# Unit-matrix matmuls ahead of eleven units of a decoder layer

## The chip, the cores and the metric

The kernel runs on the eight cores of one Trainium2 chip, the same program on each with a batch share of its own. The cores exchange nothing. The metric is the device time in microseconds (us) of the slowest core.

## What is computed

One pre-norm decoder layer over x of shape (32, 100, 256): each step adds to x the result of a block on the normalised x.

```
x = x + attention(layernorm(x))             # 32 heads, 8 key/value heads, rope, causal, sinks
x = x + cross_attention(layernorm(x), ctx)  # 16 heads, causal over the first 100 rows of ctx
x = x + ffn(layernorm(x))                   # gate and up, silu, down; rows rounded to fp8 steps
return x
```

## The kernel before

Each core has four sequences of 100 rows, in two groups of two (g = 0 and 1). A group passes through layer norm (`ln`, `nrm`), the transposed input (`xT`), ten quads of query and key heads (`qk` 0 to 9), values (`v`), row maxima of the scores (`M`, turned by `mT`), scores (`S`), weighted values (`V`), the transposed outputs (`OT`), the projection (`Y`), the same for the cross attention (kind `c`), and the feed-forward part (`y`, `qT`, `G`, `U`, `h`, `tq`, `tT`, `D`). Weights are loaded by SyncE's queue (`wload`) and split into a high and a low half by ScalarE and VectorE (`wsplit`). A list written out by hand, `ORDER` (L62 to L126), holds all units of both groups in one sequence; every engine walks it and does its own part of each unit. So each engine's instructions run in that order, and engines wait for each other by semaphores alone.

TensorE's results go to five PSUM tiles: three wide ones and two narrow ones, each kind used in turn. `claim` (L329) is the wait for the tile's last reader, `drained` (L337) the wait for the reader of some other unit's tile. The units that the change touches all take narrow tiles. The tile of a unit was last used by the narrow unit two before it in the list:

- `qk` 2, 4, 5, 7 and 8 of group 0 take over from `qk` 0, `qk` 3, `v` 0, `qk` 6 and `v` 1; `qk` 0 and 3 of group 1 from `qk` 9 of group 0 and `v` 0 of group 1.
- the last `Y` takes over from `tT` 1 of group 0, then `tT` 0 of group 1 from that `Y`, `tT` 1 from `qT` 1, and `D` 1 from `D` 0.

A quad (L663 to L672) waits for its tile and for the split `xT`, in group 0 also for VectorE's low half of its weights (`lo_done`, written at L1119), and then issues 12 matmuls of 128x200 columns. ScalarE adds the bias (L851), VectorE multiplies by cosine and sine (L1209, L1210), GpSimd sums (L1000, L1001), ScalarE and VectorE split the sum again (L859, L365), and SyncE's queue writes it to memory and reads it back as `QA` and `KA`. Values are read by VectorE at L1217, row maxima taken at L1225.

At the end of group 1, `tT` (L746) turns the rounded rows, which VectorE writes at L1323; ScalarE copies them (L910, L911), and `D` (L753) multiplies them by the down weights. Between the two `tT` lie `qT` 1, `G` 1, `U` 1 (L743) and `D` 0. After the last `D`, VectorE scales and adds (L1329, L1332) and the output is stored.

Of the kernel before, what the change touches and what calls it, by code (L numbers as in the profile page):

```python
# [15 lines left out]
B, T, D = 32, 100, 256  # L16
# [29 lines left out]

POOL_SPLITS = frozenset((1, n) for n in range(QUADS)) | {(0, 0)}
FAST = ((1, 0), (1, 1))

QUAD_ORDER = [8, 9] + list(range(8))  # L50

# [81 lines left out]
def build(nc, io):  # L133
# [21 lines left out]
    with ExitStack() as ctx:  # L155
# [15 lines left out]
        wgT = sb("wgT", [P, CD, F], F16)  # L171
# [157 lines left out]
        def claim(at, *t):  # L329

            return free[slot_of[at[0], t]], before[at[0], t] + 1
# [15 lines left out]
        def tile(at, *t):  # L347
            return slot[slot_of[at[0], t]]
# [163 lines left out]
        def _(pe):  # L512
# [11 lines left out]
            def columns(b):  # L524
                return slice(b * T, (b + 1) * T)

            def scores_for_max(at, g, kind, b, j):

                t = ("M", kind, b, j)
                wait(pe, claim(at, *t))  # L530
                if kind == "a":
                    wait_at(pe, ka_ld, g, 96, 96)
                    wait_at(pe, qa_ld[j], g, 64, 64)
                    if g == 0:
                        pe.wait_ge(later_ld, 16 * len(later))
                        pe.wait_ge(zeroed, ZEROED)
                else:
                    wait(pe, drained(at, "xq", b))
                    wait_at(pe, xk_ld, g, 128, 128)
                    if g == 0:  # L540
                        pe.wait_ge(xqk_zero, 1)
                for k in range(2):
                    pe.matmul(tile(at, *t)[0:T, k, 0:4 * T], idb[0:T, :], maskM[:], start=True, stop=False)  # L543
                    if kind == "a":
                        for h in range(4):
                            head = 8 * j + 4 * k + h
                            ins = pe.matmul(tile(at, *t)[0:T, k, h * T:(h + 1) * T], QA[:, head, columns(b)],  # L547
                                            KA[:, head // 4, columns(b)], start=False, stop=(h == 3))
                    else:
                        ins = pe.matmul(tile(at, *t)[0:T, k, 0:4 * T].rearrange("p (h n) -> p h n", h=4), XQ[:, j, columns(b)],  # L550
                                        XK[:, 0, j, 4 * k:4 * k + 4, columns(b)], start=False, stop=True)
                ins.then_inc(full_sem(at, *t), 1)
# [42 lines left out]
            def outputs_to_columns(at, kind, b, j):  # L595
                t = ("OT", kind, b, j)
                n = 4 if kind == "a" else CD
                wait(pe, claim(at, *t),
                     drained(at, "V", kind, b, j if kind == "a" else 1))
                for c in range(n):  # L600
                    ins = pe.transpose(tile(at, *t)[:, 0, c * T:(c + 1) * T],
                                       ON[kind][:, j % 2, c * P:(c + 1) * P], id32[0:T, 0:T])
                ins.then_inc(full_sem(at, *t), 1)


            def project(at, kind, b):
                t = ("Y", kind, b, 0)
                n, w = (16, wo) if kind == "a" else (CD, wxo)
                if at[0] == 0 and b == 0:
                    pe.wait_ge(lo_done, split_done("wo" if kind == "a" else "wxo"))  # L610
                wait(pe, claim(at, *t), *(drained(at, "OT", kind, b, j) for j in range(4 if kind == "a" else 1)))
                for c in range(n):
                    ins = product(tile(at, *t)[0:T, 0, 0:D], lambda i: OT[kind][i][:, c, :], lambda i: w[i][:, c, :],
                                  HL, c == 0, c == n - 1)
                ins.then_inc(full_sem(at, *t), 1)

            def part(at, g, i, unit):
# [44 lines left out]
                    ins.then_inc(done, 1)  # L662
                elif what == "qk":  # L663
                    wait(pe, claim(at, *unit), drained(at, "xT", 1))
                    if g == 0:
                        pe.wait_ge(lo_done, split_at[unit[1]] + 1)
                    for h in range(2):
# [54 lines left out]
                elif what == "xv":  # L722
                    wait(pe, claim(at, *unit), drained(at, "ctxT"))
                    if g == 0:
                        pe.wait_ge(lo_done, split_done("wkv"))
                        pe.wait_ge(wkv_fixed, 1)
                    product(ps[0:T, 0, 0:D], lambda k: CT[:, columns(unit[1])], lambda k: wkv[k][:, D:2 * D],
                            ((0, 0), (0, 1))).then_inc(done, 1)
                elif what == "qT":
                    wait(pe, claim(at, *unit))  # L730
                    pe.wait_ge(q_rdy, job_at[g, ("y" if what == "qT" else "tq", unit[1])])
                    for c in range(CD):
                        ins = pe.transpose(ps[:].bitcast(F16)[:, 0, c * T:(c + 1) * T], yq[:, unit[1], c * P:(c + 1) * P],
                                           id16[0:T, 0:T])
                    ins.then_inc(done, 1)
                elif what in ("G", "U"):
                    w = wgT if what == "G" else wuT
                    wait(pe, claim(at, *unit), drained(at, "qT", unit[1]))
                    if g == 0:
                        wait(pe, drained(at, "turn rows", FC - 1))  # L740
                    for h in range(2):
                        for c in range(CD):
                            ins = pe.matmul(ps[0:T, h, 0:FH], qT[:, c, :], w[:, c, h * FH:(h + 1) * FH],  # L743
                                            start=(c == 0), stop=(c == CD - 1))
                    ins.then_inc(done, 1)
                elif what == "tT":  # L746
                    wait(pe, claim(at, *unit))
                    pe.wait_ge(q_rdy, job_at[g, ("y" if what == "qT" else "tq", unit[1])])
                    for c in range(FC):
                        k = P if c < FC - 1 else FL  # L750
                        ins = pe.transpose(ps[:].bitcast(F16)[0:k, 0, c * T:(c + 1) * T], tq[:, c * P:c * P + k], id16[0:T, 0:T])
                    ins.then_inc(done, 1)
                elif what == "D":  # L753
                    wait(pe, claim(at, *unit), drained(at, "tT", unit[1]))
                    if g == 0:
                        wait(pe, drained(at, "turn rows", FC + CD - 1))
                    for c in range(FC):
                        k = P if c < FC - 1 else FL
                        ins = pe.matmul(ps[0:T, 0, 0:D], tT[0:k, c, :], wdT[0:k, c, :], start=(c == 0), stop=(c == FC - 1))
                    ins.then_inc(done, 1)  # L760
# [652 lines left out]
```

## Time and profile before

| | us |
|---|---|
| median of three runs | 256.64 |
| the three runs | 251.57, 256.64, 270.29 |
| the profiled execution | 251.15 |
| its span, slowest core of the eight (core 5) | 248.8 |
| spans of the other cores | 247.2 to 248.6 |

Of the page's span TensorE's matmuls are busy for 72%, VectorE for 77%, ScalarE 42%, GpSimd 49%. The chain that ended last is 47% VectorE and 24% TensorE. A row of a timeline gives the start in us from the span's first instruction, how long it took, the engine, the line, the operation, out<-in with the shapes, and in brackets how long the engine had been idle and what released it. A matmul's record is longer than the distance to the next one, since matmuls are pipelined; where a stream runs, the distance between two starts is what one costs.

A window's row gives its ends, its length, the busy us of PE (TensorE's matmuls), PEld (its weight loads), DVE (VectorE), ACT (ScalarE) and POOL (GpSimd) with their counts, TensorE's granted clock (1.00 is 2.4 GHz, 0.50 is 1.2 GHz), the DMA share and GB/s.

### The profile page before, as it was taken

How to read it: one execution, taken by the hardware profiler on the slowest of the kernel's cores; microseconds unless marked ns; L12 is line 12 of the kernel's file. 1: busy time of each engine (PE TensorE's matmuls, PEld its weight loads, DVE VectorE, ACT ScalarE, POOL GpSimd, SP SyncE). 2: the span in 40 equal slices, each digit the busy share in tenths (PEclk: the TensorE clock that was granted, in tenths of full speed). 3: DMA queues.
4: the chain of work that ended last, by engine and by line, in shares of the span. 5: the costliest groups of instructions: out<-in, count | busy, mean ns of one | idle time of the engine just before them, and what ended most of it. 6: DMA issues, size and time to landing. Idle time of an engine off the chain costs nothing.

```text
span 248.4 us, 4746 instructions; the slowest of 8 cores (247.2 to 248.8 us)
## 1 busy us (share of the span) xinstructions
PE 179.4 (72%) x1692; PEld 152.1 (61%) x1692; DVE 192.0 (77%) x437; ACT 104.0 (42%) x236; POOL 121.4 (49%) x125
## 2 busy tenths in 40 slices
PE   0065745647367999899987999999999897760703
PEld 0052624636356889698866879999988776740401
DVE  0396897798989698989989788662699798989581
ACT  3114564435246497846133555371342234442211
POOL 3146567793987987879860062514130334403000
PEclk9999599799889999999999999999999999995555
DMA  5965855545764157783401021000100000000000
GB/s 103 236 231 150 273 164 148 145 124 129 166 181 109 57 129 197 214 178 98 91 9 35 4 61 40 26 1 3 25 11 1 5 0 6 16 0 16 0 16 16
DMA packets 24416, 21.20 MB, mean 85 GB/s; under 512 B 16370, under 2 KB 20314, under 8 KB 24394
## 3 DMA queue, kind: packets, MB, share of 16 engines
q1 hardware_dynamic: 23850, 19.47, 29.6%
q0 software_dynamic: 544, 1.44, 2.4%
q8 instruction: 13, 0.21, 0.4%
q14 instruction: 9, 0.07, 0.1%
HBM read 15.88 MB, written 4.51 MB: 82 GB/s over the span
## 4 chain that ended last, share of the span: by engine, by line
DVE 47%; PE 24%; issue 13%; POOL 7%; ACT 5%; DMA 2%; SPq 1%; DVEq 0%; ACTq 0%; POOLq 0%
PE slot L590 7%; PE slot L519 3%; DVE rope L1210 3%; DVE row_max_a L1225 3%; POOL rope_sums L1000 3%; DVE rope L1209 2%; DVE attn_out L1263 2%; PE slot L571 2%; PE slot L563 2%; DVE attn_outT_lo L1097 2%; DVE wo_lo L1119 2%; DVE row_max_c L1225 2%; DVE ffn_rows L1079 2%; PE slot L743 2%; DMA maskT_m<-neg_max_a 2%
## 5 line engine op out<-in xcount | busy, mean ns | idle before, releaser
L519 PE MATMUL slot<-xT_hi,wqk_hi 128*128 128x200 f16 x80 | 22.5, 282 | 19.8 <-DVE wqk_lo L1119 7.9
L1000 POOL TENSOR_TENSOR rope_sums<-rope 128x200 f32<-128x200 f32 x20 | 21.6, 1078 | 13.8 <-DVE rope L1210 13.2
L970 POOL TENSOR_TENSOR ffn_rows<-ffn_rows 128x512 f32<-128x512 f32 (+2 forms) x8 | 11.6, 1450 | 34.1 <-DVE ffn_rows L1079 34.1
L590 PE MATMUL slot<-V,probs 100*100 100x68 f32 x256 | 25.0, 251 | 0.0
L590 PEld LDWEIGHTS slot<-V,probs 100*100 100x100 f32 x256 | 24.1, 168 | 0.9 <-issue 0.3
L519 PEld LDWEIGHTS slot<-xT_hi,wqk_hi 128*128 128x128 f16 x80 | 8.7, 109 | 22.7 <-issue 12.5
L519 PE MATMUL slot<-xT_lo,wqk_hi 128*128 128x200 f16 x80 | 22.5, 282 | 0.0
L519 PE MATMUL slot<-xT_hi,wqk_lo 128*128 128x200 f16 x80 | 22.5, 281 | 0.0
L987 POOL TENSOR_TENSOR rstd<-var_eps,half 100x1 f32<-100x1 f32 (+1 forms) x10 | 6.4, 636 | 25.7 <-DVE var_eps L1158 25.7
L872 ACT ACTIVATE probs<-slot 100x800 f32<-100x800 f32 x16 | 13.3, 834 | 11.5 <-PE slot L567 11.5
L543 PE MATMUL slot<-maskM,idb 100*100 100x400 bf16 x48 | 16.9, 352 | 1.4 <-issue 0.5
L519 PE MATMUL slot<-wo_hi,attn_outT_hi 128*100 128x256 f16 x64 | 17.5, 273 | 0.5 <-DVE wo_lo L1119 0.5
L859 ACT ACTIVATE split<-rope_sums 128x400 f16<-128x400 f32 x20 | 10.6, 532 | 17.0 <-POOL rope_sums L1001 13.5
L851 ACT ACTIVATE rope<-slot,bqk 128x200 f32<-128x200 f32 x40 | 14.7, 421 | 6.9 <-PE slot L519 6.7
L519 PE MATMUL slot<-wo_hi,attn_outT_lo 128*100 128x256 f16 x64 | 17.4, 273 | 0.0
L519 PE MATMUL slot<-wo_lo,attn_outT_hi 128*100 128x256 f16 x64 | 17.4, 272 | 0.0
L1225 DVE TENSOR_REDUCE row_max_a<-slot 100x8 f32<-100x800 f32 x16 | 16.2, 1026 | 0.5 <-PE slot L547 0.4
L661 PE MATMUL slot<-id,XN 100*128 100x100 f32 x16 | 3.0, 296 | 16.7 <-DVE XN L1166 15.3
L1210 DVE TENSOR_TENSOR rope<-rope,sinT 128x400 f32<-128x400 f32 x20 | 14.8, 740 | 0.0
L590 PE MATMUL slot<-XV,xprobs 100*100 100x68 f32 x128 | 12.6, 252 | 1.9 <-issue 1.9
L975 POOL TENSOR_TENSOR qT_tT<-ffn_rows,ffn 128x512 f16<-128x512 f32 (+2 forms) x8 | 13.7, 1709 | 0.6
L590 PEld LDWEIGHTS slot<-XV,xprobs 100*100 100x100 f32 x128 | 12.0, 168 | 2.4 <-issue 2.1
(205 smaller groups left out, 588.6 us busy)
## 6 DMA issues: line engine op xcount, KB each, us to landing
rotated_qk<-split SPq DMA_DIRECT2D x20, 200.0 KB, 2.0
QA<-rotated_qk SPq DMA_DIRECT2D x32, 100.0 KB, 3.0
XK<-in_woT SPq DMA_DIRECT2D x8, 256.0 KB, 3.7
QA<-in_wqkT SPq DMA_DIRECT2D x6, 256.0 KB, 8.7
maskT_m<-in_maskT SPq DMA_DIRECT2D x2, 625.0 KB
XK<-in_wqkT SPq DMA_DIRECT2D x4, 256.0 KB, 4.4
KA<-rotated_qk SPq DMA_DIRECT2D x8, 100.0 KB, 2.6
ffn_rows<-in_w_down SPq DMA_DIRECT2D x2, 352.0 KB, 3.3
```

The lines of the kernel that those rows point to most:

```text
L519: ins = pe.matmul(out, a(x), b(y), start=(first and i == 0), stop=(last and i == len(pairs) - 1))
L543: pe.matmul(tile(at, *t)[0:T, k, 0:4 * T], idb[0:T, :], maskM[:], start=True, stop=False)
L590: ins = pe.matmul(tile(at, *t)[0:T, n // 4, (n % 4) * W:(n % 4) * W + W], PR[kind][:, p, n * T:(n + 1) * T], v, start=True, stop=True)
L851: ins = act.activation(ab[:, n % 2, h, :], tile(at, *unit)[:, 0, h * N:(h + 1) * N], ACT.Identity, bias=bqk[:, 2 * u + h:2 * u + h + 1])
L859: act.activation(R[n % 2][:, 0:2, :], rsum[:, n % 2, :, :], ACT.Copy).then_inc(rope_hi, 1)
L872: act.activation(PR[kind][:, j % 2 if kind == "a" else 0, :].rearrange("p (k n) -> p k n", k=2), tile(at, *unit)[0:T, :, 0:4 * T], ACT.Exp ...
L970: pool.tensor_tensor(w, w, wf[2][0:rows, 0:m * cols], ALU.subtract).then_inc(row_sub, 1)
L975: pool.tensor_tensor(wq[0:rows, 0:m * cols].rearrange("p (m n) -> p m n", m=m), w.rearrange("p (m n) -> p m n", m=m), cnt.unsqueeze(1).bro ...
L987: pool.tensor_tensor(rstd[n][:, c], ve[n][:, c], half[:, c], ALU.pow).then_inc(ln_rstd[n], 1)
L1000: pool.tensor_tensor(rsum[:, k, 0, :], abcos[:, k, 0, :], ab[:, k, 1, :], ALU.subtract)
L1210: dve.tensor_tensor(ab[:, k], ab[:, k], sinT[:].unsqueeze(1).broadcast_to([P, 2, N]), ALU.mult).then_inc(rope_rot, 1)
L1225: dve.tensor_reduce(mx[kind][b][:, 8 * j:8 * j + 8], ps[0:T, :, 0:4 * T].rearrange("p k (h n) -> p k h n", n=T), AX.X, ALU.max).then_inc(f ...
```

## The change

A table, WARM, holds a count for eleven units: seven quads and four of the last units of group 1. Where a unit stands in it, TensorE multiplies the unit matrix (128x128) by 200 columns of the split input (quads) or by 512 columns of the gate weights (the four others), count times, into that unit's own PSUM tile; the unit's first real matmul overwrites it. The matmuls stand behind the wait for the tile. In `Y`, `OT` and `D` the wait is parted for this, so that the wait for the data follows them; in `tT` it already followed. In a quad they stand behind both the tile's wait and the wait for `xT`, and ahead of the wait for the weights, which only group 0 has.

```
+WARM = {(0, "qk", 2): 20, (0, "qk", 4): 9, (0, "qk", 5): 7, (0, "qk", 7): 14, (0, "qk", 8): 9, (1, "qk", 0): 9, (1, "qk", 3): 18}
+WARM.update({(1, "Y", "c", 1, 0): 3, (1, "tT", 0): 18, (1, "tT", 1): 18, (1, "D", 1): 3})
...
+            def keep_busy(at, *t):
+
+                n = WARM.get((at[0], *t), 0)
+                x = xT[1][0][:, 0, :] if t[0] == "qk" else wgT[:, 0, 0:512]
+                for k in range(n):
+                    pe.matmul(tile(at, *t)[:, 0, 0:x.shape[1]], id16[:], x, start=True, stop=True)
...
@@ project
-                wait(pe, claim(at, *t), *(drained(at, "OT", kind, b, j) for j in range(4 if kind == "a" else 1)))
+                wait(pe, claim(at, *t))
+                keep_busy(at, *t)
+                wait(pe, *(drained(at, "OT", kind, b, j) for j in range(4 if kind == "a" else 1)))
...
@@ qk
                     wait(pe, claim(at, *unit), drained(at, "xT", 1))
+                    keep_busy(at, *unit)
                     if g == 0:
                         pe.wait_ge(lo_done, split_at[unit[1]] + 1)
...
@@ tT
                     wait(pe, claim(at, *unit))
+                    keep_busy(at, *unit)
                     pe.wait_ge(q_rdy, job_at[g, ("y" if what == "qT" else "tq", unit[1])])
...
@@ D
-                    wait(pe, claim(at, *unit), drained(at, "tT", unit[1]))
+                    wait(pe, claim(at, *unit))
+                    keep_busy(at, *unit)
+                    wait(pe, drained(at, "tT", unit[1]))
```

`OT` and `qT` get the same line; none of their units stands in the table.

## Rows read from the trace of the kernel before

**Rows 1.** The page's 40 slices of the span: TensorE's granted clock in tenths.

```profile
PEclk9999599799889999999999999999999999995555
```

**Rows 2.** Timeline of core 5, TensorE, the quads' stage.

```profile
27.75 0.25 PE L519 MATMUL slot<-xT_hi,wqk_hi 128*128 128x200 f16 x1 [3.60 <-DVE wqk_lo L1119]
...
35.24 0.25 PE L519 MATMUL slot<-xT_hi,wqk_hi 128*128 128x200 f16 x1 [1.98 <-DVE wqk_lo L1119]
...
37.78 0.35 PE L519 MATMUL slot<-xT_hi,wqk_hi 128*128 128x200 f16 x1 [0.71 <-DVE V L1217]
...
39.59 0.37 PE L519 MATMUL slot<-xT_hi,wqk_lo 128*128 128x200 f16 x1
...
43.40 0.25 PE L519 MATMUL slot<-xT_hi,wqk_hi 128*128 128x200 f16 x1
...
44.35 0.25 PE L519 MATMUL slot<-xT_hi,wqk_lo 128*128 128x200 f16 x1
46.93 0.25 PE L519 MATMUL slot<-xT_hi,wqk_hi 128*128 128x200 f16 x1 [2.33 <-DVE wqk_lo L1119]
...
55.07 0.33 PE L519 MATMUL slot<-xT_hi,wqk_hi 128*128 128x200 f16 x1 [1.71 <-DVE xT_lo L1097]
...
66.27 0.31 PE L519 MATMUL slot<-xT_hi,wqk_hi 128*128 128x200 f16 x1 [3.08 <-DVE V L1217]
```

**Rows 3.** Timeline of core 5, VectorE, the same stage.

```profile
40.78 0.95 DVE L1209 TENSOR_TENSOR rope<-rope,cosT 128x400 f32<-128x400 f32 x1 [0.51 <-ACT rope L851]
...
46.70 0.56 DVE L1209 TENSOR_TENSOR rope<-rope,cosT 128x400 f32<-128x400 f32 x1
...
69.92 0.69 DVE L1119 SCALAR_TENSOR_TENSOR wo_lo<-XK,wo_hi 128x512 f16<-128x512 f32 x1 [1.84 <-ACT wo_hi L773]
```

**Rows 4.** Timeline of core 5, ScalarE, the same stage.

```profile
58.49 0.72 ACT L851 ACTIVATE rope<-slot,bqk 128x200 f32<-128x200 f32 x2
...
69.79 0.73 ACT L851 ACTIVATE rope<-slot,bqk 128x200 f32<-128x200 f32 x2
```

**Rows 5.** Core 0: window from 25 to 60 us, then two records of TensorE.

```profile
25.00:60.00 35.00, 23.93 (x160) 19.16 (x161) 30.36 (x49) 18.46 (x44) 23.20 (x24) 0.71 0.59 161
...
26.19 0.33 PE L519 MATMUL slot<-xT_hi,wqk_hi 128*128 128x200 f16 x1 [3.10 <-DVE wqk_lo L1119]
...
79.30 0.34 PE L563 MATMUL slot<-maskT_m,idb 103*100 103x400 bf16 x1 [1.85 <-DMA maskT_m<-neg_max_a]
```

**Rows 6.** Core 4: the same window and records.

```profile
25.00:60.00 35.00, 21.16 (x162) 16.75 (x163) 29.25 (x48) 18.42 (x44) 23.73 (x24) 0.85 0.60 165
...
26.35 0.33 PE L519 MATMUL slot<-xT_hi,wqk_hi 128*128 128x200 f16 x1 [4.16 <-DVE wqk_lo L1119]
...
79.76 0.34 PE L563 MATMUL slot<-maskT_m,idb 103*100 103x400 bf16 x1 [1.85 <-DMA maskT_m<-neg_max_a]
```

**Rows 7.** Timeline of core 5, TensorE, the last units.

```profile
217.79 0.54 PE L751 MATMUL slot<-id,ffn_rows 100*128 100x100 f16 x6
...
222.08 0.95 PE L759 MATMUL slot<-wdT,qT_tT 128*100 128x256 f16 x6
229.66 0.80 PE L751 MATMUL slot<-id,ffn_rows 100*128 100x100 f16 x6 [6.63 <-DVE ffn_rows L1323]
...
231.68 1.38 PE L743 MATMUL slot<-wgT,qT_tT 128*100 128x352 f16 x4 [0.52 <-ACT qT_tT L888]
...
234.03 1.65 PE L759 MATMUL slot<-wdT,qT_tT 128*100 128x256 f16 x6
241.99 0.80 PE L751 MATMUL slot<-id,ffn_rows 100*128 100x100 f16 x6 [6.31 <-DVE ffn_rows L1323]
243.69 1.66 PE L759 MATMUL slot<-wdT,qT_tT 128*100 128x256 f16 x6 [0.90 <-ACT qT_tT L911]
```

**Rows 8.** Timeline of core 5, VectorE, the last units.

```profile
233.10 0.95 DVE L1287 SCALAR_TENSOR_TENSOR ffn<-slot,sx,sg_bc 100x704 f32<-100x704 f32 x1 [2.41 <-PE slot L743]
...
234.27 0.89 DVE L1294 TENSOR_TENSOR ffn<-slot,su_bc 100x704 f32<-100x704 f32 x1 [0.22 <-PE slot L743]
```

More of the change, by code:

```diff
@@ L597, in outputs_to_columns @@
                 n = 4 if kind == "a" else CD
-                wait(pe, claim(at, *t),
-                     drained(at, "V", kind, b, j if kind == "a" else 1))
+                wait(pe, claim(at, *t))
+                keep_busy(at, *t)
+                wait(pe, drained(at, "V", kind, b, j if kind == "a" else 1))
                 for c in range(n):
@@ L610, in project @@
                     pe.wait_ge(lo_done, split_done("wo" if kind == "a" else "wxo"))
-                wait(pe, claim(at, *t), *(drained(at, "OT", kind, b, j) for j in range(4 if kind == "a" else 1)))
+                wait(pe, claim(at, *t))
+                keep_busy(at, *t)
+                wait(pe, *(drained(at, "OT", kind, b, j) for j in range(4 if kind == "a" else 1)))
                 for c in range(n):
@@ L753, in part @@
                 elif what == "D":
-                    wait(pe, claim(at, *unit), drained(at, "tT", unit[1]))
+                    wait(pe, claim(at, *unit))
+                    keep_busy(at, *unit)
+                    wait(pe, drained(at, "tT", unit[1]))
                     if g == 0:
```

## Prediction

> **What bounds the kernel now.** I read the granted clock over the span first, because the added matmuls do no work of the layer: all they can change is the clock of TensorE and the moment at which its next real matmul starts. The page's clock row shows full clock through the middle, dips in the first third, and half clock in the last four of 40 slices, some 25 us [rows 1]. Then I went through TensorE's timeline of the quads' stage and asked of each wait what ended it [rows 2], followed the units on ScalarE and VectorE that read the quads [rows 3, 4], set two cores with different clocks beside each other [rows 5, 6], and read the last units [rows 7, 8].
>
> In the quads' stage TensorE waits for others: for VectorE's weight halves (3.60, 1.98 and 2.33 us), for a PSUM tile that VectorE still reads (0.71 and 3.08), and for VectorE's split of `xT` (1.71) [rows 2]. It isn't the engine that sets the pace there. Core 0 ran 25 to 60 us at a mean clock of 0.71 and took 53.11 us from its third quad (26.19) to its first scores (79.30) [rows 5]; core 4 ran at 0.85 and took 53.41 us (26.35 to 79.76) [rows 6]. A higher clock in this stage bought nothing. In the last units it is different: one pair of rows is left, nothing else covers TensorE, and VectorE waits 2.41 us for `G` [rows 8], TensorE 6.63 and 6.31 us for VectorE [rows 7]. Both stand on the path to the end.
>
> **What one added matmul costs.** Eleven steps of a quad take 0.95 us at full clock (43.40 to 44.35) and 1.81 us at half (37.78 to 39.59) [rows 2]: 0.086 and 0.165 us for 200 columns. The record itself tells the clock: 0.25 us at full, 0.37 at half [rows 2]. For 512 columns I scale by the columns: 0.22 and 0.42 us, an estimate from these rows. What decides is whether an added matmul stands ahead of the wait that ends last or behind it. It stands behind the wait for the tile, so only a wait for weights or data covers it.
>
> **Quads 2, 4 and 8 of group 0: 20, 9 and 9 added, cost 0.** Their wait is for weights, and the added work runs inside it: 20 x 0.165 = 3.3 us even at half clock in 3.60 us, 9 x 0.165 = 1.5 us in 1.98 and in 2.33 [rows 2]. For quad 8 the tile itself comes free somewhere inside the 2.33 us, so up to 0.7 could show at half clock; I take 0, since its record shows full clock. Were the cover gone, the three would cost 3.3, 1.5 and 1.5.
>
> **Quad 5 of group 0: 7 added, -0.4 to +1.2, taken -0.1.** Here TensorE waits for VectorE's read of `v` 0, which is the tile (0.71 us, released by L1217) [rows 2]. The seven come after it: 0.6 us at full clock, 1.2 at half. The quad ran at half clock, and VectorE idled 0.51 us for it [rows 3]. If the earlier additions hold the clock, the quad takes 1.0 instead of 2.0 us, so it ends 0.4 earlier, which VectorE can use. If they don't, VectorE waits 1.2 longer. Of the two, the full clock is likelier, since the additions at quads 2 and 4 fill most of two waits; a core already at full clock loses 0.1.
>
> **Quad 7 of group 0: 14 added, 0 to +1.9, taken 0.** TensorE runs into it with no wait at 43.40 [rows 2], so all 14 delay it. At full clock it ends at 43.40 + 1.2 + 1.0 + 0.2 (a matmul's end behind its last start) = 45.8, ScalarE's two reads end 0.73 later, at 46.55, and VectorE takes it up at 46.70 (0.73 is a read in [rows 4], 46.70 in [rows 3]). At half clock it ends at 47.9, and VectorE would wait 1.9. The records at 43.40 and 44.35 show full clock [rows 2], so 0.
>
> **Quad 0 of group 1: 9 added, 0 to +0.3, taken +0.25.** The last wait (1.71) is for VectorE's split of `xT` [rows 2], ahead of the added matmuls, and no wait for weights follows in group 1. The record of 0.33 at 55.07 is close to half clock. 55.07 + 1.5 + 2.0 + 0.2 = 58.8, and ScalarE takes the quad up at 58.49 [rows 4]: 0.3 late. At full clock it is hidden.
>
> **Quad 3 of group 1: 18 added, 0 to +1.6, taken +1.6.** This is the largest term. The 3.08 us before 66.27 are a wait for the tile (VectorE's read of `v` 0 of group 1, L1217) [rows 2]; the 18 can't start in it. They start where it ends, and the record of 0.31 at 66.27 shows the clock falling at that moment. At half clock the quad ends at 66.27 + 18 x 0.165 + 12 x 0.165 + 0.2 = 71.4; ScalarE reads it at 69.79 [rows 4], so 1.6 late. At full clock throughout it ends at 69.0 and nothing is late. In between, if the clock rises with 20 of the 30 done, it ends at 70.6, 0.8 late. I take the upper end, as the clock falls here before the added work starts and the span is that of the slowest of eight cores. Queued behind the quad on ScalarE and VectorE, in the list's order, are its rope, the row maxima and `mT`, whose rows go through SyncE's queue to the first scores. VectorE waited 1.84 us for ScalarE just before [rows 3], and that wait gets longer. From the first scores on I see no cover for it, so it goes through to the end.
>
> **The last units, -1.8 to +1.5, taken -0.4.** The 3 ahead of `Y` wait with it for `OT` and cost nothing. At full clock throughout, three things shrink. `D` takes 0.95 instead of 1.65 us [rows 7], 0.70 for 6 x 256 columns, so `G` with 4 x 352 saves 0.64. VectorE's 0.22 us of waiting for `U` goes [rows 8]. `tT` takes 0.54 instead of 0.80 [rows 7]; ahead of `D` 1 that counts 0.26, and `D` 1 saves 0.70. Sum 1.8. The first `tT` isn't on the path, as `qT` 1 follows it and waits for VectorE's rows in any case. The other end: 18 x 0.42 = 7.6 us at half clock, in the 6.3 us between `D` 0 (ends 235.7) and the last `tT` (241.99) [rows 7], makes 1.3 late, and the three ahead of `D` 1 can add 0.2. But at full clock 18 take 3.9 us. The first 18 start when `Y`'s tile is read, some 0.3 us after TensorE's record at 222.08 has ended [rows 7], at about 223.3, and end at 227.2: TensorE then idles 2.4 us before `tT` at 229.66 and does only eight short transposes before `G` at 231.68. What such an idle does the quads show: after 1.98 us quad 4 started at full clock (0.25) and quad 5 was at half; after 3.08 us the clock fell as work began; after 2.33 us it stayed [rows 2]. Two of three fell. So I count a quarter of the 1.8.
>
> The Trainium skill (TensorE: Matmul & The Clock Gate, Why this matters for your kernels) advises keeping idle gaps between bursts of matmuls short, since the clock drops in a long one; with the wait of 6.63 us cut to 2.4 by that advice the clock would hold and the sum be 1.4 us lower. The trace agrees for one wait of that length and not for the other two.
>
> **Sum.** 0 - 0.1 + 0 + 0.25 + 1.6 - 0.4 = +1.35. Against the profiled execution's 251.15 us that is 252.5 us. The median of the three runs shown, 256.64, lies 5.5 above that execution.
>
> **The rivals.**
> 1. The clock holds through the last units, and the added work of group 1 costs about half: -1.8 + 0.25 + 0.8 = -0.75, 250.4 us; with quad 3 free, 249.0. For it: the added 18 are most of each wait. Against it: the idle that is left, and the two waits after which the clock fell.
> 2. The change doesn't do what it says: the added matmuls are hidden or make up for themselves everywhere, and the clock where it counts is as before: 251.2 us. For it: cores 0 and 4 show that the clock of the quads' stage is worth nothing. Against it: quads 0 and 3 of group 1 have no wait left to hide in.
> 3. Slower by over 2%: the additions behind the last wait run at half clock and VectorE has no slack for them. Quads 5 and 7 of group 0 and 0 and 3 of group 1 have 48; 48 x 0.165 = 7.9 us, 259.0 us. It decides from 5.0 us on, that is 30 of the 48 exposed. Against it: ScalarE takes quads 0 and 3 up 3.4 and 3.5 us after they start [rows 2, 4], of which the quad itself needs 2.2.
>
> **How the numbers follow.** The forecast, a small loss of 0.3 to 3.5 us, has 0.62; rival 1 0.17, rival 2 0.12, rival 3 0.07, a gain of over 2% (5.0 us, nearly three times the whole of what the last units hold) 0.02. Within 2%, about what a measurement of this kernel can tell from no change, lies nearly all of the forecast and rivals 1 and 2: 0.91. The range goes from 249.6, which takes in most of rival 1, to 258.0, which reaches into rival 3 and is the forecast plus the 5.5 by which the median shown lies above its profiled execution. The forecast's own range is 251.4 to 254.7.
>
> **What would show it.** In the quads' stage: half-clock records should become rare between 28 and 45 us with no gain in the time to the first scores; quads 0 and 3 of group 1 should start 0.8 to 1.5 and 1.5 to 3.0 us after their tile or `xT` is ready; ScalarE's read of quad 3 should come 1 to 2 us later against the third quad, and the first scores with it. In the last units the clock should hold past 223 us, `tT` should not start late, and `G` should run at half clock again on most cores. If `G`, `U` and `D` 1 run at full clock on the slowest cores, the last term is wrong, and if quad 3's records show full clock, the largest one is.

## The result, and the profile after

The changed kernel takes 258.03 us (median of 4 runs), the kernel before, beside it on the same chip, 254.1 us. The ratio is 1.025, 95% interval [1.021, 1.030]: slower by 2.5%. Every ratio here leaves out executions of either kernel in a second, slower state (the cores of one half of the chip at a lower clock, or a time over 1.5% above the kernel's fastest), so 1.025 is not 258.03 by 254.1. The forecast was 252.5 us and no change that can be told; the time lies just past the upper end of the range. The profiled execution took 258.29 us with a span of 256.5, against 251.15 and 248.8 before.

First the clock and the spans: the page's clock row (core 3's; the row of [rows 1] is core 4's), then the view by core.

```profile
PEclk9999988977795899799799999999999999999586
```

```profile
core 0: 254.0 us, clock 0.930
core 1: 248.1 us, clock 0.952
...
core 3: 256.5 us, clock 0.925
...
core 5: 249.2 us, clock 0.944
```

Against [rows 1] two things differ: in the last four slices the clock is no longer at half throughout, and in the first third the dips have moved to later slices, down to 0.5 in the 13th (77 to 83 us), just ahead of the first scores, which start at 84.95 on this core. Before, core 3's own row had its 0.5 in the 11th slice (62 to 68 us). The cores, all of them between 247 and 249 us before, now end between 248.1 and 256.5.

Core 5's TensorE in the quads' stage (start, us, then the record; in brackets the idle time ahead and what ended it), as in [rows 2]:

```profile
26.89 0.35 PE L523 MATMUL slot<-xT_hi,wqk_hi 128*128 128x200 f16 x1 [2.36 <-DVE wqk_lo L1138]
...
37.01 1.35 PE L536 MATMUL slot<-xT_hi,id 128*128 128x200 f16 x7 [1.43 <-DVE V L1236]
42.78 1.38 PE L536 MATMUL slot<-xT_hi,id 128*128 128x200 f16 x14
45.78 0.95 PE L536 MATMUL slot<-xT_hi,id 128*128 128x200 f16 x9 [0.60 <-DVE V L1236]
...
55.10 1.66 PE L536 MATMUL slot<-xT_hi,id 128*128 128x200 f16 x9 [1.97 <-DVE xT_lo L1116]
66.61 2.23 PE L536 MATMUL slot<-xT_hi,id 128*128 128x200 f16 x18 [2.00 <-DVE V L1236]
77.21 0.25 PE L702 MATMUL slot<-id,row_max_a 100*32 100x100 f32 x1 [3.16 <-DVE row_max_a L1244]
```

The same core's ScalarE and VectorE at quad 3 of group 1, and GpSimd, as in [rows 3, 4]:

```profile
70.87 0.75 ACT L870 ACTIVATE rope<-slot,bqk 128x200 f32<-128x200 f32 x2 [1.23 <-PE slot L523]
```

```profile
71.65 0.57 DVE L1228 TENSOR_TENSOR rope<-rope,cosT 128x400 f32<-128x400 f32 x1 [1.29 <-ACT rope L870]
72.14 1.71 DVE L1229 TENSOR_TENSOR rope<-rope,sinT 128x400 f32<-128x400 f32 x1
```

```profile
72.45 0.96 POOL L369 TENSOR_TENSOR split<-rope_sums,split 128x400 f16<-128x400 f32 x1
```

This is where the front, the stretch up to the first scores, loses its time. I count from the third quad's first record (27.75 before [rows 2], 26.89 after). ScalarE reads quad 3 at 43.98 instead of 42.04, 1.9 later; 1.6 was forecast. But then VectorE's product with `sinT`, 0.57 us at that place before, takes 1.71: it ends only when GpSimd's `split`, which started while it ran, is over (73.41). So the turn of the maxima (`mT`, L702) comes 3.1 later (50.32 instead of 47.22), and the first scores 3.07 later (55.68 instead of 52.61). On all eight cores that product took 0.57 to 0.63 us before; after, it is 1.57 to 1.71 on five cores, and on cores 3 and 7 it starts 1.5 us later behind ScalarE's read than elsewhere and takes 0.97. Only core 1, whose clock was full at quad 3 and whose ScalarE was 0.75 later than before, still has 0.57, and its first scores are 0.8 later (52.98 against 52.21). The profiles of all seventeen kernels of this case, eight cores each, say the same: where a sum or a `split` of GpSimd runs beside this product (37 of 136 records) it takes 0.97 to 1.83 us, and elsewhere 0.56 to 0.63.

The Trainium skill (SBUF — State Buffer, Who interferes with whom) says that VectorE and GpSimd share one pair of ports under an exclusive lock, so that the later of two such operations blocks. The records agree that one waits for the other, 1.14 us at this place. They don't show the order of that rule: by its record the product starts 0.31 us ahead of `split`, and it is the product that waits.

Cores 0 and 4, for [rows 5, 6]: the window from 25 to 60 us (the clock is the third number from the end), then TensorE's records.

```profile
25.00:60.00 35.00, 23.51 (x209) 19.47 (x210) 30.46 (x49) 18.70 (x44) 24.92 (x25) 0.90 0.61 158
...
26.12 0.26 PE L523 MATMUL slot<-xT_hi,wqk_hi 128*128 128x200 f16 x1 [1.87 <-DVE wqk_lo L1138]
...
64.93 3.18 PE L536 MATMUL slot<-xT_hi,id 128*128 128x200 f16 x18 [2.62 <-DVE V L1236]
...
75.57 0.33 PE L702 MATMUL slot<-id,row_max_a 100*32 100x100 f32 x1 [3.33 <-DVE row_max_a L1244]
...
78.52 0.37 PE L523 MATMUL slot<-xT_hi,wqk_hi 128*128 128x200 f16 x1
...
82.15 0.33 PE L574 MATMUL slot<-maskT_m,idb 103*100 103x400 bf16 x1
```

```profile
25.00:60.00 35.00, 23.23 (x207) 19.38 (x208) 30.46 (x49) 18.68 (x44) 24.91 (x25) 0.90 0.56 150
...
80.92 0.34 PE L574 MATMUL slot<-maskT_m,idb 103*100 103x400 bf16 x1
```

Core 0's clock went from 0.71 to 0.90, and its first scores from 53.11 to 56.03 us after the third quad. Here a second loss shows: TensorE waits 3.33 us ahead of `mT` (2.25 before), the clock falls in that wait, and the next quad runs at half clock (0.37 at 78.52).

The last units, core 5's TensorE and one record of VectorE, for [rows 7, 8]:

```profile
225.61 4.06 PE L536 MATMUL slot<-wgT,id 128*128 128x512 f16 x18 [0.42 <-DVE ffn_rows L1292]
231.80 0.56 PE L768 MATMUL slot<-id,ffn_rows 100*128 100x100 f16 x6 [2.13 <-DVE ffn_rows L1342]
...
233.84 0.77 PE L759 MATMUL slot<-wgT,qT_tT 128*100 128x352 f16 x4 [0.52 <-ACT qT_tT L907]
234.44 0.92 PE L759 MATMUL slot<-wuT,qT_tT 128*100 128x352 f16 x4
235.15 1.65 PE L778 MATMUL slot<-wdT,qT_tT 128*100 128x256 f16 x6
...
244.60 1.20 PE L778 MATMUL slot<-wdT,qT_tT 128*100 128x256 f16 x6
```

```profile
234.65 0.95 DVE L1306 SCALAR_TENSOR_TENSOR ffn<-slot,sx,sg_bc 100x704 f32<-100x704 f32 x1 [1.72 <-PE slot L759]
```

The first 18 end 2.1 us ahead of `tT`, as worked out (2.4). Core 5 is the one core on which both `G` and `U` still ran above half clock; on the other seven `U` took 1.38 us as before. `D` 1 takes 0.99 us on three cores, 1.20 and 1.43 on two, and 1.65 to 1.69 on the other three, as before. From the last `tT` to the end it is 5.6 to 6.5 us on seven cores, against 6.6 to 6.8 before.

**Where the 7.9 us of the slowest core are.** Core 3 ended at 248.6 us before and at 256.5 after. Its third quad starts 0.9 later; from there to the first scores it takes 57.81 instead of 52.44, 5.4 more; from the first scores to the end 171.6 instead of 169.9, 1.7 more, although its last units are faster. Over all cores the median way to the first scores grows by 3.0 us (52.5 to 55.5), and behind them cores 0, 3 and 7 take 171.6 to 172.0 us, the other five 166.6 to 169.8.

### The profile page after: what moved, and what is told of

Its sections match the earlier page's. It is cut to its first block, busy times and chain, and to the rows that moved or that the text cites. A ratio compares the mean times of both kernels' runs of the same rounds, so it can differ in the third digit from the quotient of the medians.

```text
span 256.5 us, 4999 instructions; the slowest of 8 cores (248.1 to 256.5 us)
## 1 busy us (share of the span) xinstructions
PE 201.1 (78%) x1820; PEld 168.2 (66%) x1820; DVE 195.9 (76%) x437; ACT 104.7 (41%) x236; POOL 122.6 (48%) x125
## 4 chain that ended last, share of the span: by engine, by line
DVE 39%; PE 35%; issue 13%; POOL 6%; ACT 4%; SPq 2%; DMA 1%; ACTq 0%; DVEq 0%; POOLq 0%
PE slot L601 9%; PE slot L523 6%; DVE rope L1229 3%; DVE rope L1228 3%; PE slot L574 3%; POOL rope_sums L1019 3%; PE slot L582 2%; DVE row_max_a L1244 2%; DVE row_max_c L1244 2%; PE slot L577 2%; PE slot L578 2%; DVE ffn_rows L1098 2%; DVE wqk_lo L1138 2%; SPq L503 2%; PE slot L759 2%
## 5 line engine op out<-in xcount | busy, mean ns | idle before, releaser
L523 PE MATMUL slot<-xT_hi,wqk_hi 128*128 128x200 f16 x80 | 23.6, 295 | 5.5 <-DVE wqk_lo L1138 3.9
L601 PE MATMUL slot<-V,probs 100*100 100x68 f32 x256 | 25.8, 256 | 0.0
L601 PEld LDWEIGHTS slot<-V,probs 100*100 100x100 f32 x256 | 24.8, 172 | 0.9 <-issue 0.3
L523 PE MATMUL slot<-xT_lo,wqk_hi 128*128 128x200 f16 x80 | 23.5, 294 | 0.0
L523 PE MATMUL slot<-xT_hi,wqk_lo 128*128 128x200 f16 x80 | 23.3, 292 | 0.0
L1228 DVE TENSOR_TENSOR rope<-rope,cosT 128x400 f32<-128x400 f32 x20 | 14.2, 708 | 4.7 <-ACT rope L870 3.2
L1229 DVE TENSOR_TENSOR rope<-rope,sinT 128x400 f32<-128x400 f32 x20 | 16.0, 800 | 0.0
L536 PE MATMUL slot<-xT_hi,id 128*128 128x200 f16 x86 | 10.6, 284 | 6.2 <-DVE V L1236 4.1
L675 PEld LDWEIGHTS slot<-id,XN 100*128 100x128 f32 x16 | 1.8, 161 | 19.7 <-issue 17.3
L807 ACT ACTIVATE ffn_rows<-ffn_rows,wr 128x256 f32<-128x256 f32 (+2 forms) x14 | 7.2, 553 | 18.4 <-DVE wr L1089 18.4
```

What stands on the lines that cost most here:

```text
L523: ins = pe.matmul(out, a(x), b(y), start=(first and i == 0), stop=(last and i == len(pairs) - 1))
L536: pe.matmul(tile(at, *t)[:, 0, 0:x.shape[1]], id16[:], x, start=True, stop=True)
L601: ins = pe.matmul(tile(at, *t)[0:T, n // 4, (n % 4) * W:(n % 4) * W + W], PR[kind][:, p, n * T:(n + 1) * T], v, start=True, stop=True)
L1228: dve.tensor_tensor(abcos[:, k], ab[:, k], cosT[:].unsqueeze(1).broadcast_to([P, 2, N]), ALU.mult)
L1229: dve.tensor_tensor(ab[:, k], ab[:, k], sinT[:].unsqueeze(1).broadcast_to([P, 2, N]), ALU.mult).then_inc(rope_rot, 1)
```

## The experiments

Edits are against the changed kernel; the two tables are `WARM` for the quads and its `update` for the last units. Where the text speaks of some quads alone, or of none, the last units' table is empty too. All ratios are to the kernel before, with 95% intervals. "The way to the first scores" is counted from the third quad, as the median of the eight cores (52.5 us before), "behind them" is from there to the core's end (median 168.7 before). One execution of each was profiled, and the first of these medians varies by itself: it is 52.4 to 53.3 us in the seven kernels here that have no addition in the front, so a shift of less than 1 us shows nothing.

**Which edits lose.** Without quad 3 of group 1, and quad 3 alone:

```diff
-(1, "qk", 0): 9, (1, "qk", 3): 18}
+(1, "qk", 0): 9}
```

> All of the change but the 18 matmuls ahead of quad 3 of group 1. If those 18 are the cause (theory A: they stand behind the wait that ends last, run at half clock and delay the first scores by 2 to 3 us, and the lateness costs more behind them), nearly all of the loss goes: first scores at most 1 us later against the third quad than before (53 to 54 us after it), ratio 0.995 to 1.005. If the additions at quads 5 and 7 of group 0 and quad 0 of group 1 carry half of it (theory B), the ratio is 1.01 to 1.015 and the first scores are still 1.5 us or more late. If the last units carry it (theory C), 1.02 to 1.025.

```diff
+WARM = {(1, "qk", 3): 18}
+WARM.update({})
```

> Only the 18 matmuls ahead of quad 3 of group 1. Theory A: ratio 1.015 to 1.03, first scores 2 to 5 us late, and the clock drops near 105 and 122 us that the changed kernel shows on its slowest cores come back. Theory B: 1.005 to 1.01. Theory C: 1.00.

Without it 1.012 [1.001, 1.023], which is theory B's ratio, but without the late first scores that B expects; alone 1.034 [1.027, 1.041], above what even A expected. Alone it moves the way to the first scores by 3.8 us (56.3); the other six quads together move it by 0.3 (52.8), which is nothing clear. So quad 3 has the front, and 1.2% lie elsewhere.

**The two halves of the change.** The four last units alone, and the seven quads alone:

```diff
+WARM = {}
```

> Only the additions at the four last units. Theories A and B: the last product (D 1) runs at full clock on several cores, 0.7 us less there, G and U mostly still at half clock: ratio 0.995 to 1.0. Theory C: 1.01 or more, with the transposed rows (tT) starting late.

```diff
-WARM.update({(1, "Y", "c", 1, 0): 3, (1, "tT", 0): 18, (1, "tT", 1): 18, (1, "D", 1): 3})
```

> Only the additions at the seven quads. Theories A and B: ratio 1.025 to 1.03, as the changed kernel without what the last units give back. Theory C: 1.00 to 1.005.

0.997 [0.993, 1.001] and 1.026 [1.022, 1.031], as A and B expected. The whole loss is the quads'. With the last units alone, seven of eight cores take 167.5 to 169.0 us behind the first scores, with a median 1.0 lower.

**Is it the clock, or the delay?** 24 more additions hold the clock ahead of `mT`, between the wait for its tile and the wait for the maxima:

```diff
+WARM.update({(0, "mT", "a", 0, 0): 24, ...})
...
-wait(pe, claim(at, *unit), drained(at, "M", kind, b, h // 8 - 1))
+wait(pe, claim(at, *unit))
+keep_busy(at, *unit)
+wait(pe, drained(at, "M", kind, b, h // 8 - 1))
```

> The whole change plus 24 unit-matrix matmuls of 200 columns ahead of the first turn of the row maxima (mT of sequence 0, between its tile's wait and the maxima). If the second half of the loss comes from the clock (theory A2: TensorE idles over 3 us ahead of that turn because VectorE is late, the clock falls, quads 4 and 5 of group 1 run at half clock and the first scores start behind them), the half-clock stretch near 75 to 82 us goes, the first scores come at most 55.5 us after the third quad on every core, their distance to the end is 167 to 169 us on nearly all cores, and the ratio is 1.005 to 1.015. If lateness alone does it (theory A1), the cores that end 4 to 6 us late stay and the ratio is 1.02 to 1.03.

```profile
74.40 3.10 PE L536 MATMUL slot<-xT_hi,id 128*128 128x200 f16 x24 [2.09 <-DVE ctxT L1118]
77.30 0.37 PE L704 MATMUL slot<-id,row_max_a 100*32 100x100 f32 x1
...
79.62 0.25 PE L523 MATMUL slot<-xT_hi,wqk_hi 128*128 128x200 f16 x1
```

1.014 [1.007, 1.021], in A2's interval, but not by a shorter way to the first scores: that is 55.9, since the 24 delay `mT` (core 0, above: 77.30 against 75.57 in the changed kernel) by as much as the quads behind it gain at full clock (0.25 at 79.62, 0.37 in the changed kernel). What it took away is the slow stage behind the first scores: no core has it (167.4 to 170.1, median 169.0).

**What that slow stage is.** On the cores that have it the clock falls again some 20 us after the first scores. Two cores of the kernel with the seven quads alone, first core 0, which has it, then core 5, which hasn't; VectorE, TensorE and GpSimd:

```profile
95.41 2.11 DVE L1088 TENSOR_SCALAR wr<-wr 128x2 f32<-128x2 f32 x1
100.25 0.69 DVE L1282 TENSOR_TENSOR attn_out<-slot,rden_a 100x512 f32<-100x512 f32 x1
...
101.09 0.53 PE L613 MATMUL slot<-id,attn_out 100*128 100x100 f32 x4 [1.62 <-DVE attn_out L1282]
...
95.42 0.61 POOL L1019 TENSOR_TENSOR rope_sums<-rope 128x200 f32<-128x200 f32 x1
95.98 0.61 POOL L1020 TENSOR_TENSOR rope_sums<-rope 128x200 f32<-128x200 f32 x1
96.54 0.94 POOL L369 TENSOR_TENSOR split<-rope_sums,split 128x400 f16<-128x400 f32 x1
```

```profile
95.71 0.45 DVE L1088 TENSOR_SCALAR wr<-wr 128x2 f32<-128x2 f32 x1
98.90 0.69 DVE L1282 TENSOR_TENSOR attn_out<-slot,rden_a 100x512 f32<-100x512 f32 x1
...
99.73 0.54 PE L613 MATMUL slot<-id,attn_out 100*128 100x100 f32 x4
...
94.96 0.61 POOL L1019 TENSOR_TENSOR rope_sums<-rope 128x200 f32<-128x200 f32 x1 [0.23 <-DVE rope L1229]
```

An operation on 128 x 2 numbers takes 2.11 us because it meets three of GpSimd's, to the end of the last (97.48); on core 5 GpSimd is half a us earlier and it takes 0.45. `attn_out` is 1.35 later, TensorE waits 1.62 us for it, and its clock falls at about 102 us. In the seventeen profiles this operation takes 2.1 us on 20 of 136 cores, each time beside three operations of GpSimd, and 0.4 to 0.5 us on the other 116, beside two. In the changed kernel cores 0, 3 and 7 have this wait of 1.6 us, the five others don't.

**How many at quad 3, and where.** Six in place of 18; and 18 that go into the wide tile of the next unit in the list, ahead of the wait for quad 3's own tile:

```diff
+WARM = {(1, "qk", 3): 6}
+WARM.update({})
```

> Only quad 3 of group 1, with 6 instead of 18. If the quad has 0.7 to 1.4 us of slack, as ScalarE's reading of it after other work shows (theory A), 6 at half clock (1.0 us) cost nothing: ratio 0.995 to 1.005, first scores 52 to 53.5 us after the third quad. If every added matmul there costs its own time and more, a third of the loss of the 18 shows: 1.01 to 1.015.

```diff
+WARM = {}
+AHEAD = {(1, "qk", 3): 18}
...
+if (g, *unit) in AHEAD:
+    wait(pe, claim((0,), "M", "a", 1, 1))
+    for k in range(AHEAD[(g, *unit)]):
+        pe.matmul(tile((0,), "M", "a", 1, 1)[:, 0, 0:N], id16[:], xT[1][0][:, 0, :], start=True, stop=True)
 wait(pe, claim(at, *unit), drained(at, "xT", 1))
```

> The same 18 matmuls at quad 3 of group 1 and no others, but issued ahead of the wait for the quad's tile, into the wide tile of the next unit (M a 1 1), which is free by then. If their place behind the wait is the fault (theory A), they run inside the wait of 3 us: ratio 0.99 to 1.005, the quad's first real matmul starts as before, 38.4 to 39.6 us after the third quad. If the work itself does harm wherever it stands (through the clock or the power), 1.01 or more.

Six: 1.024 [1.014, 1.035]. Ahead of the wait: 1.015 [1.006, 1.024]. Both miss theory A, though it holds for the stage it spoke of: the way to the first scores is 53.0 and 52.8. The loss now lies behind the first scores (170.0 and 170.1). My theory so far didn't have that. With the 18 ahead of the wait, the two cores that end last, 3 and 5, have the stage with `attn_out` and take 173.6 and 174.5 us there, though their first scores come only 52.8 and 53.6 us after the third quad: a late front isn't needed for that stage.

**Group 0's quads**, all five, and 2, 4 and 8 alone:

```diff
+WARM = {(0, "qk", 2): 20, (0, "qk", 4): 9, (0, "qk", 5): 7, (0, "qk", 7): 14, (0, "qk", 8): 9}
```

> Only the five quads of group 0. By the prediction's terms they cost nothing (ratio 0.995 to 1.005, first scores 52 to 53.5 us after the third quad, quads 5 to 9 mostly at full clock). If quads 5 and 7 expose their additions where the clock is half (theory B), the first scores come up to 1.2 us later on the cores where quad 5 starts 11.2 us after the third quad, and the ratio is 1.005 to 1.01.

```diff
+WARM = {(0, "qk", 2): 20, (0, "qk", 4): 9, (0, "qk", 8): 9}
```

> Only the quads 2, 4 and 8 of group 0, with 20, 9 and 9. All five quads of group 0 gave 1.0097. Theory N (the forecast's zeros for quads 2, 4 and 8 hold, the loss of group 0 is in quads 5 and 7): ratio 0.998 to 1.002, first scores 52.2 to 53.5 us after the third quad. Theory P (these three cost as well, as the additions end past the row that frees the quad): ratio 1.004 to 1.010.

1.010 [1.004, 1.015] and 1.011 [1.004, 1.017]. The way to the first scores is 53.1 and 52.6: quads 5 and 7 together seem to cost 0.5, the other three 0.1, neither of them clear. For the three quads theory N's first scores come with theory P's loss. Again the rest lies behind the first scores (170.3 and 169.7). TensorE's waits over 82 to 232 us on core 1 (total, times, longest), all five quads, then the three:

```profile
PE slot L574 <- DMA maskT_m<-neg_max_a: 1.2, 2, 0.8
```

```profile
PE slot L574 <- DMA maskT_m<-neg_max_a: 0.9, 1, 0.9
```

Before, no core waited over 0.2 us there. With five quads seven of eight cores wait 1.2 to 1.7 us, with six additions at quad 3 six cores 1.4 to 1.9. Ahead of the end of every one of these waits, by 2.2 to 3.6 us, a transfer starts in the queue that the profile calls instructions. The change without quad 3 has such waits as well, 0.3 to 0.9 us each on all eight cores, 11 and 76 us behind the first scores. The changed kernel has none, so what they cost in that 1.2% is no part of its loss.

**Instructions without additions.** So the next kernels have no addition, only increments of a semaphore that nobody waits for, at TensorE's start. First 12 and 118 of them, as many instructions as 6 and 59 additions with their weight loads:

```diff
+for k in range(12):
+    stand(pe)
 pe.wait_ge(const_ld, 16 * len(consts))
```

> No unit multiplication at all. TensorE's program instead gets twelve increments of a semaphore that nobody waits for, at its very start, where it waits for the constants: as many instructions as six additions with their weight loads, none of them near any other work. In every profile with a slower stage behind the first scores in which VectorE was not late, TensorE waited 0.3 to 1.9 us for a transfer of the maxima, and a transfer of instructions (queue 8) lay 2.5 to 4 us ahead of the end of that wait; in the kernel before it lies elsewhere. Theory F (the number of instructions ahead moves these fetches, and one of them falls on the transfers of the maxima): as in the kernel with six additions at quad 3 alone, a wait of 1.4 to 1.9 us for the maxima some 58 us after the first scores on most cores, first scores 52.2 to 53.5 us after the third quad, ratio 1.005 to 1.015. Theory A (what cost is the additions themselves, by the place of TensorE's work): no such wait, ratio 0.998 to 1.002.

> The same with 118 increments, as many instructions as the 59 additions of the five quads of group 0, which alone gave 1.0097. Theory F: waits for the maxima 11 and 76 us after the first scores on most cores, together 1.2 to 1.7 us as there, while the quads and the first scores stand as in the kernel before; ratio 1.004 to 1.009. Theory A: no such wait, ratio 0.998 to 1.002.

Twelve instructions: 1.020 [1.013, 1.027]. Core 3: SyncE's issue of the transfers of the maxima and TensorE's wait for them, in the timeline:

```profile
133.41 1.80 SPq L483 DMA_DIRECT2D maskT_m<-neg_max_a  x3
...
138.09 0.34 PE L576 MATMUL slot<-maskT_m,idb 103*100 103x400 bf16 x1 [1.61 <-DMA maskT_m<-neg_max_a]
```

The view of the transfers in three windows: the second and the third of them, issued from 134 to 134.6 us and from 134.6 to 135 (number, KB, us to landing), and the instructions from 135.5 to 136 (packets, MB, share).

```profile
maskT_m<-neg_max_a SPq DMA_DIRECT2D x1, 6.2 KB, 1.8
...
maskT_m<-neg_max_a SPq DMA_DIRECT2D x1, 6.2 KB, 3.3
...
q8 instruction: 1, 0.02, 13.3%
```

The same two views of the kernel before, core 1 (windows 134 to 135 and 137 to 138):

```profile
132.99 1.80 SPq L479 DMA_DIRECT2D maskT_m<-neg_max_a  x3
...
136.18 0.34 PE L563 MATMUL slot<-maskT_m,idb 103*100 103x400 bf16 x1
```

```profile
maskT_m<-neg_max_a SPq DMA_DIRECT2D x2, 6.2 KB, 1.8
...
q8 instruction: 1, 0.02, 5.8%
```

Before, the instructions come at 138.0 us, when the maxima have landed, each 1.8 us after its issue. With the program twelve instructions longer they come at 135.8, while the last of the three transfers is under way; that one takes 3.3, the two ahead of it 1.8. Four of eight cores wait 1.5 to 2.1 us there, at the place where the kernel with six additions waits. On these four the instructions start 55.9 to 56.4 us behind the first scores; on three others, which don't wait, 57.8 to 60.2. That is theory F's wait, on half of the cores, with a ratio above its range. The wait isn't the whole of the 2.0%: the eighth core, core 1, ends last (254.4), and it has the stage with `attn_out` (first scores at 53.3, 174.9 us behind them).

With 118 increments the waits stand 11 and 76 us after the first scores, as with the five quads, on core 1:

```profile
PE slot L576 <- DMA maskT_m<-neg_max_a: 3.0, 3, 1.7
```

(1.2 of it in the stage in question; the rest is the wait at the first scores, which the kernel before has too.) All eight cores take 170.7 to 171.8 us behind the first scores. Its ratio, 1.027 [1.022, 1.033], can't be read: the increments keep TensorE until 19 us, and the third quad starts at 31.7 instead of some 26 us.

Then 76 and 36 increments, as many instructions as quads 2, 4 and 8, and as quad 3 of group 1:

> No addition at all, and 76 increments at TensorE's start, as many instructions as the 38 additions of the quads 2, 4 and 8, which alone gave 1.0105 with first scores no later than before. Theory F (that loss is the place of the instruction fetches, not the additions): waits of 0.4 to 0.9 us for the maxima about 57 us after the first scores, ratio 1.005 to 1.015. Theory A (the three quads' additions themselves): no such wait, ratio 0.998 to 1.002.

> No addition at all, and 36 increments at TensorE's start, as many instructions as the 18 additions of quad 3, which alone gave 1.0341 with first scores 2 to 5 us later than before. Theory S (quad 3 loses by both: some 1 to 1.5% by the place of the fetches, the rest by 18 additions that run past the row): waits for the maxima of 0.4 to 1.2 us some 57 us after the first scores, first scores 52.2 to 53.5, ratio 1.005 to 1.015. Theory Q (quad 3 loses by its additions alone): ratio 0.998 to 1.003. Theory C (by the code alone): ratio 1.025 or more.

1.017 [1.011, 1.022] and 1.005 [1.003, 1.007], with the way to the first scores at 52.7 and 52.4. With 76, three cores wait 0.4 to 0.8 us for the maxima, and core 6, among others, for another small transfer:

```profile
134.86 0.49 PE L556 MATMUL slot<-maskM,idb 100*100 100x400 bf16 x1 [1.88 <-DMA XK<-xsplit]
```

With 36, all eight wait 0.3 to 0.9 us for the maxima. So quads 2, 4 and 8 lose nothing by their additions that 76 idle instructions don't lose as well (theory F, its ratio just above the range); of quad 3's 3.4% the instructions alone make 0.5 (theory S), and the rest comes with the additions.

**The seven quads with a longer program still**, 84 increments beside them:

> The seven quads warm as in the change (86 additions, 172 instructions), and 84 increments at TensorE's start, so that its program is 256 instructions longer from the first scores on, not 172. The seven quads without the increments gave 1.0261, first scores 54 to 58 us after the third quad, and two of eight cores a slower stage behind them. Theory T (the seven quads' loss is time that the additions take in the front, and what follows from its length): first scores again 54.5 to 57.5 us after the third quad on most cores, ratio 1.015 to 1.028. Theory F (it is the place of the instruction fetches as well in the front): first scores 52.2 to 53.5, ratio 0.998 to 1.008.

1.033 [1.029, 1.038]; the way to the first scores is 55.7, no core waits over 0.2 us for the maxima, and VectorE's product at quad 3 takes 0.97 to 1.83 us on all eight. That is theory T, with a loss a little above its interval: it is time in the front.

**The last units, longer:**

```diff
+WARM = {}
-(1, "tT", 0): 18, (1, "tT", 1): 18
+(1, "tT", 0): 27, (1, "tT", 1): 24
```

> Only the last units warm, with 27 multiplications at the first turn of the tail and 24 at the second, in place of 18 and 18. With 18 the clock still fell after the first turn, G and U stood at 1.38 us each, and the ratio was 0.997. Theory G (the idle 2.1 us left between the 18th multiplication and the turn is what lets the clock fall): G and U at about 0.6 us each on most cores, the distance of the two turns 11.0 to 11.6 us instead of 12.33, ratio 0.992 to 0.995. Theory K (the clock falls there whatever TensorE multiplies into the turn's tile, because the wait in the third unit ahead of it counts too): G and U stay at 1.38 us, distance 12.33, ratio 0.996 to 0.998. Theory L (the nine more run past the rows and delay the turn): the distance of the turns stays or grows, ratio 1.000 or more.

```profile
222.14 6.00 PE L536 MATMUL slot<-wgT,id 128*128 128x512 f16 x27 [0.42 <-DVE ffn_rows L1292]
228.34 0.56 PE L768 MATMUL slot<-id,ffn_rows 100*128 100x100 f16 x6 [0.20 <-DVE ffn_rows L1342]
...
230.38 0.77 PE L759 MATMUL slot<-wgT,qT_tT 128*100 128x352 f16 x4 [0.52 <-ACT qT_tT L907]
```

Theory G: `G` and `U` take 0.77 us on all eight cores (core 0 above), and six cores end 166.7 to 166.9 us after their first scores, 2 less than before. Ratio 0.9955 [0.9914, 0.9995], a little short of G's range: the one version whose interval ends below 1, and only just. The gain of the time is smaller than that of a core. In the executions that the ratio compares the median core ends 2.0 us earlier (246.4 instead of 248.4), but the slowest, which sets the time, stands 2.9 us behind it instead of 1.6. In the profiled execution core 2 has the stage with `attn_out` (175.2 us behind first scores that come at 52.4) and core 6 a wait of 1.9 us for the maxima.

## Why the prediction missed

**Quad 3 of group 1 is the step that failed.** Its additions start when the wait for the tile ends, run at half clock for all or part of their time (2.2 to 3.2 us for 18 on seven cores, 1.72 on core 1) and make ScalarE 0.8 to 2.5 us late: this part was as forecast, and so was "it goes through to the end". What was mis-sized is the term, 1.6 us and called an upper bound. Alone it measured 3.8, and the whole front of the change 3.0. The bound took VectorE's operations behind the quad to last as long as before. Pushed 1 to 2 us later they met GpSimd's, and one product went from 0.57 to 1.6 us (or started 1.5 us late and took 0.97); the longer wait ahead of `mT` then let the clock fall, and the quads behind it ran at half. That the product is stretched by GpSimd is read from the records of all profiles; no run here moved GpSimd's operation by itself. That the place of the additions is the fault is shown by a run: the same 18 ahead of the tile's wait leave the first scores at 52.8.

**Behind the first scores I had no term.** "It goes through to the end" took the stage there as a fixed length. It isn't: 1.4 us of delay by the same kind of meeting, and a clock that falls on it, cost three of eight cores some 3 us, and the time is the slowest core's. On those three cores the clock was at half until 0.3 to 0.5 us ahead of the first scores (on core 3 until 84.67 of 84.95 us), on the others it had risen earlier. All 20 cores of the seventeen profiles that have the long operation share this: on 17 the clock was at half until 0.3 to 0.7 us ahead of the first scores, on three it fell with them or within 2 us behind, and on six of the 20 the front was hardly late (52.4 to 53.9 us). Holding the clock at `mT` removed the stage (1.014), but moved the first scores too. Half clock alone doesn't decide: core 5 of the kernel before was at half until 0.4 us ahead and hasn't the stage. What does isn't settled. Nor do the fetches of instructions explain it in the change: there no core waits over 0.2 us for the maxima.

**Quads 2, 4 and 8: 0** holds for the additions (0.1 us in the front, and 76 instructions without any addition cost as much). **Quads 5 and 7: -0.1 and 0**, measured +0.5 together, which isn't told from nothing; at quad 5 the clock was full on three cores only (0.77 us for the seven) and at half on four (1.35), in spite of the earlier additions. **Quad 0 of group 1: +0.25** can't be told either inside the 0.3 that all six quads cost without quad 3.

**The last units: -0.4**, measured about -1.0 on the median core (the time itself, 0.997, isn't told from no change). The half-clock `G` was forecast and its cause too: the 2.1 us left ahead of `tT`. With 0.2 us left the clock held on all eight cores, with 2.1 on one. The Trainium skill (TensorE: Matmul & The Clock Gate, Why this matters for your kernels) advises keeping idle gaps between bursts of matmuls short. These two gaps agree with it. `D` 1 was the part I under-weighed: with the last units alone its 18 and 3 additions held the clock there on six of eight cores, in the changed kernel on three.

**The rivals.** Rivals 1 and 2 fell. (Rival 1's 249.0 with quad 3 free is 249.6 by its own terms, -1.8 + 0.25.) Rival 3 has the size (259.0), but not the mechanism: not 48 additions were exposed, but quad 3's 18, made larger by what met them later. Summed anew, +3.0 in the front and -1.0 in the last units make +2.0 for the median core (its span grew from 248.4 to 250.6); core 3, with 5.4 in the front and 1.7 behind it, sets the time.

## What to carry over

Additions that wait behind the tile are free only if the last wait comes after them; ask of each one whose record starts next, and what that engine's operations will run beside once they are late. A term of 1 to 2 us on VectorE's path has no upper bound from before where GpSimd works in the gaps. And compare a kernel with added instructions against one with as many idle ones: part of what an edit seems to cost is where its instructions are fetched.

## What the runs showed of the hardware

- **A longer program moves the fetches of instructions, and a fetch can delay a small transfer beside it.** The kernel with twelve increments at TensorE's start is 2.0% slower; a transfer of 6.2 KB that met one took 3.3 us instead of 1.8, and on four cores TensorE waited 1.5 to 2.1 us there. How much of the 2.0% that wait is, no run shows. The Trainium skill (Runtime: NRT & Kernel Launch, Instruction fetch mechanics) has instructions fetched in blocks of 16 KiB, 256 instructions, and calls the price of crossing into one mostly hidden. The size agrees with the profile's 0.02 MB; the price doesn't, where a fetch falls on a transfer that TensorE waits for, and there the measurement decides.
- **VectorE's small operation may wait for several of GpSimd's in a row**: 128 x 2 numbers took 2.11 us instead of 0.45 beside three of them, a product of 128 x 400 took 1.71 instead of 0.57.
- **Behind the same front a core can be 5 to 6 us slower.** With first scores at 52.4 to 53.6 us, some cores took 173.6 to 175.2 us behind them (18 additions ahead of the tile's wait, twelve increments, the last units longer) instead of 168.7. On all of them the clock was at half just ahead of the first scores or just behind them. Which core is hit changes from kernel to kernel, and one is enough to set the time of all eight.
